# Local attention: the block of keys ahead of a tile is turned and multiplied with v for 64 queries instead of 128

### Which function is being tuned?

```python
def local_attention(q, k, v):
    b, h, n, d = q.shape
    w = n // WINDOW                                  # WINDOW = 64
    bq = q.reshape(b, h, w, WINDOW, d) * QK_SCALE
    bk = k.reshape(b, h, w, WINDOW, d)
    bv = v.reshape(b, h, w, WINDOW, d)
    def look_around(t):                              # the window before, and the own one
        p = jnp.pad(t, ((0, 0), (0, 0), (1, 0), (0, 0), (0, 0)))
        return jnp.concatenate([p[:, :, :w], p[:, :, 1:]], axis=3)
    bk, bv = (look_around(bk), look_around(bv))
    ...
    sim = jnp.einsum('bhwid,bhwjd->bhwij', bq, bk)
    mask = (i < j) | (i > j + WINDOW) | (j == -1)
    sim = jnp.where(mask, -jnp.finfo(sim.dtype).max, sim)
    attn = jax.nn.softmax(sim, axis=-1)
    out = jnp.einsum('bhwij,bhwjd->bhwid', attn, bv)
    return out.reshape(b, h, n, d)
```

### What does the change do?

For the earlier block of keys, the transposes take the first 64 queries alone (64 partitions of probabilities against a 64x64 identity), and the product with v runs over 64 columns instead of 128. The own block now comes first in the product, over all 128 columns, and the earlier block is added to the first 64 of them. The turned probabilities of a head take 192 columns instead of 256, so each eviction is of 384 columns instead of 512.

```diff
@@ local_attention @@
+        QUERIES = P + LWIN
...
-        probs_T = [sb(f"probs_T{n}", [P, 2, BANK]) for n in range(2)]
+        probs_T = [sb(f"probs_T{n}", [P, 2, 2 * QUERIES]) for n in range(2)]
...
@@ turn_probs @@
                     for j in range(G):
-                        for own in range(2):
-                            col = j % 2 * 2 * P + own * P
-                            mm = pe.transpose(g.ps[:, 5 + j // 2, col:col + P], probs[s][:, j, own * P:(own + 1) * P], g.ident[:])
+                        col = j % 2 * QUERIES
+                        pe.transpose(g.ps[:, 5 + j // 2, col:col + P], probs[s][:, j, P:2 * P], g.ident[:])
+                        mm = pe.transpose(g.ps[:, 5 + j // 2, col + P:col + QUERIES], probs[s][TOP, j, 0:P], g.ident[TOP, TOP])
                     mm.then_inc(turn_done, 1)
...
@@ product @@
                     for pair in range(2):
-                        for own in range(2):
+                        for own, width in ((1, P), (0, LWIN)):
                             for odd in range(2):
                                 h = s * G + 2 * pair + odd
-                                col = odd * 2 * P + own * P
-                                mm = pe.matmul(g.ps[64 * odd:64 * odd + 64, 7, h // 2 * P:(h // 2 + 1) * P],
-                                               v_ring[:, t + own, h * LDH:(h + 1) * LDH], probs_T[s][:, pair, col:col + P],
-                                               start=(own == 0), stop=(own == 1), tile_position=(0, 64 * odd))
+                                col = odd * QUERIES + (1 - own) * P
+                                mm = pe.matmul(g.ps[64 * odd:64 * odd + 64, 7, h // 2 * P:h // 2 * P + width],
+                                               v_ring[:, t + own, h * LDH:(h + 1) * LDH], probs_T[s][:, pair, col:col + width],
+                                               start=(own == 1), stop=(own == 0), tile_position=(0, 64 * odd))
                     mm.then_inc(product_done, 1)
...
@@ evacuate, on ScalarE and on VectorE @@
-                    act.activation(probs_T[s][:, 1, :], g.ps[:, 6, :], ACT.Copy).then_inc(turned6, 1)
+                    act.activation(probs_T[s][:, 1, :], g.ps[:, 6, 0:2 * QUERIES], ACT.Copy).then_inc(turned6, 1)
...
-                    dve.tensor_copy(probs_T[s][:, 0, :], g.ps[:, 5, :]).then_inc(turned5, 1)
+                    dve.tensor_copy(probs_T[s][:, 0, :], g.ps[:, 5, 0:2 * QUERIES]).then_inc(turned5, 1)
```

### Where does the old version spend its time?

One profiled execution on the slowest core, in us unless ns is written; L12 is line 12 of the kernel. 1 busy time (PEld: TensorE's weight loads), 2 busy tenths in 40 slices (PEclk: granted clock), 3 DMA queues, 4 the chain that ended last, 5 costly groups with the idle time before them and its releaser, 6 DMA issues. The chain is left out here.

```text
span 3548.7 us, 90571 instructions
## 1 busy us (share of the span) xinstructions
PE 3191.3 (90%) x35624; PEld 2159.8 (61%) x35624; DVE 2718.2 (77%) x5772; ACT 2046.0 (58%) x4127; POOL 1193.7 (34%) x818
## 2 busy tenths in 40 slices
PE   5799999979996999999999999998498898799988
PEld 3356555558885665655665656565377774577763
DVE  4577877645556888888888888888577777677867
ACT  2265656643334666666666666665376665466754
POOL 0100000010000233333333333333487873588861
PEclk8799999979998999999999999999699999899999
DMA  3200010010001333333333333332000000000000
GB/s 109 100 20 27 19 28 19 10 44 0 0 0 53 77 82 79 78 81 80 83 77 81 81 82 80 76 81 65 31 2 2 2 1 31 1 1 1 0 7 24
DMA packets 332102, 152.27 MB, mean 43 GB/s; under 512 B 290611, under 2 KB 304571, under 8 KB 331036
## 3 DMA queue, kind: packets, MB, share of 16 engines
q1 hardware_dynamic: 331724, 147.01, 16.5%
HBM read 35.71 MB, written 10.53 MB: 13 GB/s over the span
## 5 line engine op out<-in xcount | busy, mean ns | idle before, releaser
L1116 ACT ACTIVATE a_probs<-ps,a_row_min 128x1024 f32<-128x1024 f32 x512 | 570.6, 1114 | 335.4 <-DVE a_row_min L1086 326.4
L1086 DVE CUSTOM_DVE_ANT_0 ps<-ps,a_later 128x1024 f32<-128x1024 f32 x512 | 623.9, 1219 | 152.8 <-PE ps L1005 152.5
L1092 DVE STREAM_TRANSPOSE a_probs<-a_probs 128x1024 f32<-128x1024 f32 x512 | 635.3, 1241 | 1.6 <-ACT a_probs L1116 1.6
L1005 PE MATMUL ps<-a_k_part,a_q_part 64*128 64x512 f32 x3072 | 490.9, 428 | 51.3 <-ACT a_probs L1116 47.3
L1038 PE MATMUL ps<-a_probs,a_v_all 32*64 32x256 f32 x16384 | 508.8, 381 | 16.4 <-issue 15.0
L1038 PEld LDWEIGHTS ps<-a_probs,a_v_all 32*64 32x64 f32 x16384 | 352.6, 131 | 154.0 <-issue 98.3
L803 ACT ACTIVATE a_probs_T<-ps 128x512 f32<-128x512 f32 x576 | 312.1, 595 | 230.8 <-PE ps L642 195.1
L1005 PEld LDWEIGHTS ps<-a_k_part,a_q_part 64*128 64x128 f32 x3072 | 255.2, 187 | 281.1 <-issue 141.0
L969 POOL TENSOR_TENSOR a_q_part<-a_whole,a_q_part 128x512 fp32r<-128x512 f32 x64 | 81.6, 1275 | 827.3 <-ACT a_whole L1126 827.3
L744 DVE TENSOR_REDUCE a_maxima<-ps 128x1 f32<-128x512 f32 (+3 forms) x512 | 247.0, 503 | 104.4 <-PE ps L614 103.6
L1832 ACT ACTIVATE t_probs<-ps,t_minus_max,t_inv_norm 128x192 f32<-128x192 f32 x512 | 255.0, 508 | 68.0 <-DVE t_minus_max L1920 63.4
(11 more groups left out here) (230 smaller groups left out, 6354.4 us busy)
## 6 DMA issues: line engine op xcount, KB each, us to landing
a_v_all<-a_v_own SPq DMA_DIRECT2D x1024, 64.0 KB, 2.1
a_q_part<-a_q_part SPq DMA_DIRECT2D x256, 128.0 KB, 2.6
qk_dram<-pj_part SPq DMA_DIRECT2D x16, 512.0 KB, 3.7
a_q_rows<-qk_dram SPq DMA_DIRECT2D x192, 32.0 KB
a_k_rows<-qk_dram SPq DMA_DIRECT2D x192, 32.0 KB
mirrored<-bias_dram SPq DMA_DIRECT2D x2, 2048.0 KB
a_w_raw<-in_w_out SPq DMA_DIRECT2D x128, 32.0 KB, 2.2
e_w<-in_w SPq DMA_DIRECT2D x3, 1024.0 KB
```

Source lines behind the costliest of these rows:

```text
L1005: mm = pe.matmul(score_bank(k, c), q_tile(J, of_q, c, w), k_parts[J % 2][of_k][rows, :], start=(m == 0), stop=(m == 2), tile_position=(64 ...
L1086: dve.tensor_tensor_reduce(out=two, in0=two, in1=later[:, at:at + SEQ], scale=1.0, scalar=3e38, op0=ALU.add, op1=ALU.min, accum_out=row_mi ...
L1092: dve.transpose(own, own).then_inc(turned, 1)
L1116: act.activation(probs[J % 2][:, w, :], two, ACT.Exp, bias=row_min[:, slot:slot + 1], scale=-1.0, accum_out=row_sum[:, J % 2, w:w + 1]).th ...
```

### How fast was the old version?

| | |
|---|---|
| time, median of 3 runs | 3557.67 us (3549.39 to 3562.81) |
| the profiled execution: its time / its span | 3550.39 us / 3548.7 us |
| mean granted TensorE clock | 0.961 of full speed |
| busy share of the span: TensorE, VectorE, ScalarE, GpSimd | 90%, 77%, 58%, 34% |
| 1024 transposes of probabilities, L1742: median of one | 273 ns |
| 2048 matmuls of probabilities with v, L1754: median of one | 273 ns |
| 128 evictions each on ScalarE, L1841, and VectorE, L1930: median of one | 605 ns, 680 ns |
| first and last start of the transposes of L1742 | 2559.3 us, 3431.7 us |

### What was expected?

It took a loop of waits per query tile, no engine alone, as the bound: 0.21 plus 0.13 us gives 0.34 us a tile, 21.8 us over two layers of 32 tiles, less 2 for ends, so 3538 us, range 3516 to 3560.

### Faster or slower?

Run time went up by 9.4%.

The changed kernel takes 3896.22 us (median; 3887.55 to 3897.54), against 3555.68 us before on the same chip: a ratio of 1.0942, with a 95% interval of 1.0923 to 1.096. The transposes of probabilities run from 2565.4 to 3774.8 us, 337 us longer than before, so practically all of the loss lies in the two layers of local attention, 5.3 us for each of their 64 tiles.

What follows compares the result with a forecast made beforehand.

Steps and rivals of the forecast that it cites:

- A transpose of 64 columns costs half of one of 128; four of them save 0.21 us a tile.: Turning of the first group in each local-attention tile: 0.104 us a transpose, four of eight halved, 0.21 us saved.
- The doubt that the forecast raised: In the turning: if weight loading sets a transpose's pace, only VectorE's 8 us remain, no change by half a per cent.
- What happens to the second group's turning and to the products is lost ahead of waits.: Second group's turning and both products: what the change saves there lies ahead of the two waits and is lost.
- VectorE's eviction is shorter by 0.13 us, and that stays.: VectorE's eviction of turned probabilities, in the loop: 384 instead of 512 columns save 0.13 of 0.69 us a tile.
- No idle time before the second maximum: VectorE's second maximum starts at 3309.39 without idling, so all its work from the first maximum on lies in the loop.
- Slower if TensorE's clock falls.: Both local-attention layers, about 760 us: more gaps lower the clock, another 5%, 38 us lost, about 3576 us; slower 0.11.

### Why was the prediction wrong?

The forecast was 3538 us, a little faster, in a range of 3516 to 3560 us; the time was 3896.22 us, against 3555.68 before. The main cause: the change alternates transposes on 128 partitions with transposes on 64, and TensorE pays about 0.15 us at each change between them. With the same transposes grouped by shape the kernel took 3559.52 us instead of 3896.22, which is the time of the kernel before (a ratio of 1.000, 0.9987 to 1.0013); with all eight transposes taken back to 128 partitions, and everything else of the change kept, it took 3557.56 us. Around this lie two followers that made a loss of some 120 us (64 tiles times 1.85 us, the first two terms at the end of this section) one of 340.

Where a tile's 5.6 us went. Two tiles of the second layer, before and after, from the start of the first group's turning to that of the next tile's (11.65 and 17.29 us):

| step of the loop | before, us | after, us | difference |
|---|---|---|---|
| turning of the first group, to the start of the projection | 0.82 | 2.77 | +1.95 |
| projection of q, k and v, to the start of the masks | 2.26 | 3.74 | +1.48 |
| masks and scores, to the first maximum | 1.32 | 1.32 | 0 |
| first maximum and shift, to the eviction | 1.10 | 1.92 | +0.82 |
| eviction, rotary products, sums, to the second maximum | 3.95 | 3.82 | -0.13 |
| second maximum and shift, to the copy of q | 1.43 | 2.94 | +1.51 |
| copy of q, to the turning | 0.77 | 0.78 | 0 |

- *A transpose of 64 columns costs half of one of 128; four of them save 0.21 us a tile.* This step failed, in sign and in size. Four narrow transposes in a row do follow each other faster, every 0.06 us, against 0.103. But in this order each stands between two wide ones. At the higher clock eight took 1.85 us instead of 0.82, so the term was +1.03 us. The doubt that the forecast raised, that the loading of weights and not the moving columns sets the pace of a transpose, was not what failed it: narrow ones by themselves were faster. The trace before had the sign of it: with no engine waited for, the weight loads stopped for 0.23 to 0.36 us where the rows went from 128 to 64 or back, and for nothing where rows and columns stayed the same. The Trainium skill, "TensorEngine Tiling (Array Packing)", section "Key Properties", states that changing the tiling mode, and not just the tile, drains TensorE. The traces agree: seven changes inside a group of eight gave 1.85 us, three (two wide, two narrow, and again) 1.26, one (grouped by shape) 0.97. A drain as such is not recorded; that it is one stays the page's word.
- *What happens to the second group's turning and to the products is lost ahead of waits.* Half right. A saving there is lost: with the products narrow and the transposes wide, the kernel took 3557.56 us, a ratio of 0.9993 (0.9978 to 1.0008), and TensorE's wait for the exponentials grew from 0.57 to 0.78 us. A loss is not. VectorE's eviction needs the second group's turning, it came 0.82 us later, and everything behind it on VectorE with it.
- *VectorE's eviction is shorter by 0.13 us, and that stays.* The size was right (0.673 to 0.540 us on the mean, with wide transposes), the path was wrong. In the middle of the loop VectorE needs the sums of ScalarE's exponentials, and from the first maximum to that point it took 3.53 us with the shorter eviction and 3.57 with the longer one. "No idle time before the second maximum" was read as a chain of VectorE alone, but a second chain of about the same length ran beside it, and behind it the second shift was held in the kernel before already: it took 0.52 us and ended with GpSimd's scaling of the probabilities. With the transposes wide and the products and evictions narrow, the median round of this loop (the first group's turning to that of the next tile) still fell from 11.59 to 11.49 us, as the traces read because ScalarE's shorter eviction (0.605 to 0.50 us) let GpSimd scale earlier; no run tried this by itself. So about this much was right by luck, and it is too little to show in the time.
- *Slower if TensorE's clock falls.* The clock did fall, but the price of 38 us was far too small, and so the end of the range was too low. It fell to its lower level, 0.50, behind idle times of 2.7 us, and what lay behind such a wait went slower: 1.48 us more for the projection and 0.92 us of the turning's 1.95 in the tile of the table. In the trace the projection took over 2.9 us in 62 of 64 tiles, against 5 before. A price from stretches at 0.98 and 1.00 could not show that.
- *Not in the prediction: VectorE's shift meets GpSimd.* The second shift, an operation on four columns, took 2.03 us, because it came about 0.3 us after GpSimd had begun an add of 2.34 us, and ended when the add ended. In the kernel before it came 0.46 us ahead of the add. With that add made to wait for the shift, and the transposes as slow as before, the kernel took 3691.88 us: 204 us of the loss went with this meeting and with the clock behind its wait. The Trainium skill, "SBUF — State Buffer", section "Who interferes with whom", says that a VectorE instruction with two SBUF inputs contends with a GpSimd instruction that reads SBUF, and that the one which comes second is fully blocked. The trace agrees: the shift reads the maxima and the norms from SBUF, and it lasted 0.16 us where the add was made to wait and 2.03 us under the add.

So the losses in that tile: slow turning by itself 1.03 + 0.82 us, the blocked shift 1.51 us, the lower clock 1.48 + 0.92 us. The same steps added up over the traces, for 62 rounds of the loop (31 in each layer), lost 327 us: 94 in the turning, 92 in the projection, 6 in masks and scores, 49 ahead of the eviction, 96 in the second maximum and shift, less 10 behind the eviction. With the add made to wait for the shift they lost 123 us: 61, 41, 0, 49, -18 and -10. In that kernel few turnings met the lower clock (3 took over 2.5 us, against 39), so about 60 us of the turning are the changes of shape themselves. As an estimate from these sums, the 327 us are about 100 of slow turning (61 + 49 - 10), 96 of the blocked shift and 131 of lower clock (33 + 92 + 6): the largest part is the clock, which the forecast had at 38 us. With like shapes grouped none of the three came.

### What carries over to other kernels?

Before narrowing a matmul or a transpose to fewer partitions, look at what stands beside it in TensorE's order: rows of 64 between rows of 128 cost about 0.15 us at each change here, about three times what halving 128 columns saves, so like shapes belong together. In a loop of waits ask of each step both what a saving and what a delay does, since slack on one side says nothing of the other. And ask which operation of VectorE a delay would push under a long operation of GpSimd.

### What did the runs show of the hardware that was not expected?

A change between 128 and 64 partitions on TensorE cost about 0.15 us, by groups of eight transposes with one, three and seven changes inside them. Narrow transposes with weights of 64x128 followed each other every 0.06 us, wide ones of 128x128 about every 0.1 us. A VectorE operation of 0.16 us was held for 2.03 us by a running GpSimd add, and in the kernel before for 0.52 us by the end of a GpSimd scaling. The granted clock was 0.50 for several microseconds in tiles that had begun with 2.7 us of idling of TensorE, and 1.00 in the middle of the second layer where these waits were 0.5 us; with waits of 0.84 us the projection behind them was slow in 31 of 64 tiles.
